# A decoder layer with routed experts on one core: h stays in SBUF, early experts' weights are split in the attention's drain, one block for both halves

**Profile.** How to read it: one execution, slowest core, us unless ns; L and a number is a source line. 1 busy time by engine, 2 the same in 40 slices (tenths; PEclk the granted TensorE clock), 3 DMA queues, 4 the chain that set the end, 5 groups by cost and what they waited for, 6 DMA issues and landing times. The chain is left out here.

```text
span 1038.0 us, 29227 instructions
## 1 busy us (share of the span) xinstructions
PE 878.0 (85%) x9549; PEld 639.0 (62%) x9550; DVE 713.2 (69%) x2266; ACT 556.2 (54%) x1097; POOL 566.8 (55%) x633
## 2 busy tenths in 40 slices
PE   1989979999898899998983059999999999998884
PEld 0444425565556555655652048889889899886773
DVE  7788568888887988888854448845455455465663
ACT  2555426777677677777773056634343343345553
POOL 6683104555666566666675234656656566553332
PEclk9999789999999999999996569999999999999998
DMA  5899922222433333333111257753323223255661
GB/s 163 257 297 289 257 72 64 74 75 74 74 74 79 79 73 75 75 74 74 44 38 31 81 175 208 185 130 47 54 42 50 51 45 50 43 128 179 183 200 21
DMA packets 109595, 111.24 MB, mean 107 GB/s; under 512 B 22570, under 2 KB 101674, under 8 KB 107405
## 3 DMA queue, kind: packets, MB, share of 16 engines
q1 hardware_dynamic: 92062, 86.22, 29.5%
q0 software_dynamic: 17408, 23.41, 12.3%
HBM read 58.40 MB, written 35.59 MB: 91 GB/s over the span
## 5 line engine op out<-in xcount | busy, mean ns | idle before, releaser
L838 DVE CUSTOM_DVE_ANT_0 junk<-psum,masks 128x384 bf16<-128x384 f32 (+1 forms) x512 | 259.5, 537 | 60.6 <-PE psum L1194 52.8
L745 ACT ACTIVATE probs<-psum 128x768 f32<-128x768 f32 (+1 forms) x256 | 200.6, 784 | 94.9 <-PE psum L1212 92.5
L1553 POOL DMA_INDIRECT out<-y,dst_row x71 | 135.9, 1914 | 181.1 <-DVE y L1638 101.5
L1743 PE MATMUL psum<-w,h 128*128 x1704 | 194.9, 274 | 5.1 <-issue 4.0
L1194 PE MATMUL psum<-ks,qz 112*128 112x384 f16 (+2 forms) x576 | 167.1, 312 | 22.7 <-DVE mx L838 19.7
L1743 PEld LDWEIGHTS psum<-w,h 128*128 128x128 f16 x1704 | 164.9, 98 | 27.1 <-issue 7.6
L1592 ACT ACTIVATE gel<-psum,b_col 128x256 f32<-128x256 f32 x224 | 92.5, 473 | 151.9 <-PE psum L1729 151.8
L1729 PE MATMUL psum<-xT_e,w 128*128 128x256 f16 x1344 | 153.3, 275 | 2.9 <-issue 1.6
L616 POOL TENSOR_SCALAR_AFFINE_SELECT probs<-probs 128x512 f32<-128x512 f32 x120 | 76.7, 639 | 126.3 <-ACT probs L745 125.8
L1729 PEld LDWEIGHTS psum<-xT_e,w 128*128 x1344 | 132.2, 99 | 19.6 <-issue 3.4
L1212 PE MATMUL psum<-qz,ks 113*128 113x256 f16 x736 | 123.3, 274 | 0.0
(11 more groups left out here) (183 smaller groups left out, 1278.7 us busy)
## 6 DMA issues: line engine op xcount, KB each, us to landing
ks<-w SPq DMA_DIRECT2D x15, 1024.0 KB, 4.8
ks<-w SPq DMA_DIRECT2D x24, 512.0 KB, 5.5
v_rows<-w SPq DMA_DIRECT2D x8, 544.0 KB, 5.0
vs<-v_rows SPq DMA_DIRECT2D x16, 272.0 KB, 5.4
w<-pe_tab SPq DMA_DIRECT2D x8, 512.0 KB, 5.5
h_rows<-w SPq DMA_DIRECT2D x8, 512.0 KB, 3.3
w<-w SPq DMA_DIRECT2D x8, 512.0 KB, 6.8
q_stack<-w SPq DMA_DIRECT2D x16, 256.0 KB, 4.9
```

What stands on the lines that cost most here:

```text
L745: a_.activation(probs[:, p % 4, 0:n, :, :].rearrange("p j a t -> p (j a t)"), flat_pt(p)[:, 0:n * TWO], ACT.Exp, scale=SCALE).then_inc(s_e ...
L838: v_.tensor_tensor_reduce(out=junk[:, s % 2, 0:width], in0=psum[:, s % 2, 0:width], in1=masks[:, at:at + width], scale=1.0, scalar=-3.0e38 ...
L1553: nc.gpsimd.indirect_dma_start(k.out, bass.IndirectOffsetOnAxis(dst_row[:, u, h:h + 1], 0), y[:, u % 2, h, :], None, compute_op=ALU.add).t ...
L1743: last = nc.tensor.matmul(ps, h16[:, r, hl, f, h * P:(h + 1) * P], k.w2_16[:, bass.ds(e * (FC * 2 * D) + (f * 2 + wl) * D, D)], start=(f = ...
```

**Timings so far.**

| | before |
|---|---|
| median of 3 runs | 1037.37 us |
| the profiled execution's own time | 1039.76 us |
| its span | 1038.0 us |
| TensorE matmul busy | 878.0 us (85%) |
| VectorE, GpSimd, ScalarE busy | 713.2, 566.8, 556.2 us |
| DRAM read and written | 58.40 and 35.59 MB |
| DMA: stores of h (8) and loads of early weight rows (8), each | 512.0 KB |
| span in 40 slices: TensorE | `1989979999898899898983059999999999998884` |
| granted TensorE clock | `9999789999999999999996569999999999999998` |
| DMA engines | `5899922222433333333111257753323223255661` |

**Reference program.**

```python
h = emb_table[x] + positional_encoding            # h: (2, 2048, 256)
xn = layernorm(h)
q, k, v = split_heads(xn @ Wqkv + bqkv)           # 16 heads of 16
# blocks of 128 queries see the block before, their own, the block after, within 128 tokens
scores = where(abs(kpos - qpos) <= 128, q @ k.T / sqrt(256), -1e30)
h = h + merge_heads(softmax(scores) @ v) @ Wout + bout
xn = layernorm(h)
gate = softmax(xn @ Wg + bg)                      # 8 experts
top_scores, top_idx = top_k(gate, 2)              # weights scaled to sum 1
for e in range(8):
    out += (gelu(xn @ W1[e] + b1[e]) @ W2[e] + b2[e]) * weight[e]
h = h + out
```

**Modification.**

- h of all 32 tiles is kept in SBUF (in room that later holds late experts' weights): the eight stores of h, the 32 loads of it and the waits for them are gone.
- The eight weight rows of experts 0 and 1 are no longer loaded and split in the first stage. They are loaded in the attention's steps 28 to 34 and split at given places of its drain; their landing buffer is the first stage's `xaT` and `qk16`.
- The scores and maxima of tiles 0 and 1 are started one group earlier, among the query and key projections of group 6, and end in group 7.
- The routing batches are five of 4 tiles, five of 2 and two of 1 (before: seven of 4, one of 3, one of 1); entries have three rings instead of two.
- Both halves are one block. Each engine runs on from the attention's program into the experts', and waits for semaphores (`attention_over`). The first late expert's rows are loaded after the first two gathers have landed and are split in slot 0's step; before, they were loaded ahead of the block's end and split ahead of slot 0.

```diff
+        attention, attention_over = attend(shared)
+        expert_work = experts(shared, attention_over)
+        with nc.Block() as block:
+            @block.sync
+            def _(sp):
+                attention.sp(sp)
+                expert_work.sp(sp)
...
-BATCHES = [(n * BATCH, BATCH) for n in range(FULL_BATCHES)] + [(TILES - BATCH, BATCH - 1), (TILES - 1, 1)]
+LARGE_BATCHES, PAIR_BATCHES = 5, 5
+BATCHES = [(n * BATCH, BATCH) for n in range(LARGE_BATCHES)]
+BATCHES += [(LARGE_BATCHES * BATCH + 2 * n, 2) for n in range(PAIR_BATCHES)] + [(TILES - 2, 1), (TILES - 1, 1)]
+EARLY_IN = {TILES - 4: (0,), TILES - 3: (1,), TILES - 2: (2,), TILES - 1: (3,), TILES + 1: (4, 5), TILES + 2: (6, 7)}
+EARLY_HI = {(TILES, 0): (0,), (TILES, 3): (1, 2), (TILES, 4): (3,), (TILES + 1, 1): (4,), (TILES + 1, 4): (5,),
+            (TILES + 2, 1): (6,), (TILES + 2, 6): (7,)}
+EARLY_LO = {(TILES, 3): (0,), (TILES, 4): (1,), (TILES, 5): (2,), (TILES + 1, 2): (3,), (TILES + 1, 4): (4,),
+            (TILES + 2, 0): (5,), (TILES + 2, 1): (6,), (TILES + 3, 6): (7,)}
...
-        ha = carve(2, GROUP, D, dt=F32)
+        h_all = carve(TILES, D, dt=F32)
...
             def body(t):
+                for n in EARLY_IN.get(t, ()):
+                    load_row(n)
...
-                if known(t):
-                    load_residual(t)
...
-                if g + 2 < GROUPS:
-                    store_h(g + 2)
-                if g + 2 < GROUPS:
-                    load_row(g + 2)
...
-            sp.wait_ge(s_tab, N_ORDER)
-            sp.wait_ge(s_pt, TILES * PAIRS)
-            first_late = sp.value_load(k.order_tab[0:1, 0:1], min_val=0, max_val=E - 1)
-            for r in range(WROWS):
-                sp.dma_start(*row_of_weights(k.w1, k.w2, weight_rows(k.ks), first_late, r)).then_inc(k.s_row[r], 16)
...
+                        if end == TILES - 3 and t == TILES + 2 and p == 1:
+                            scatter(n, range(count), range(TOPK))
+                        if end == TILES - 2 and t == TILES + 2 and p == 7:
+                            scatter(n, range(count), range(TOPK))
+                        if end == TILES - 1 and t == TILES + 3 and p == 7:
+                            scatter(n, range(count), range(TOPK))
...
                 for m in range(4):
                     project_qk(g, m)
+                    if g == GROUPS - 2:
+                        some_scores(0, 2 * m, 2)
...
+        def attention_over(eng, steps=N_TABLE):
+            eng.wait_ge(s_rank, len(BATCHES))
+            eng.wait_ge(s_warm, 1)
+            eng.wait_ge(s_ge, 2 * TILES)
+            eng.wait_ge(s_tab, steps)
+            for r in range(ENTRY_RINGS):
+                eng.wait_ge(s_sc1[r], entries_in_ring(r))
+            eng.wait_ge(s_h2o, TILES * 16)
...
-        block = ph.enter_context(nc.Block())
...
+            attention_over(sp, N_BIG_TABLE)
             for s in range(SLOTS):
+                if s == BIG:
+                    sp.wait_ge(s_tab, N_TABLE)
                 load(s // RING, s % RING)
                 if s % RING == RING - 1 and s // RING < LATE:
                     if s // RING == 0:
+                        for u in two:
+                            sp.wait_ge(s_x[u], HALVES * 16)
+                        sp.wait_ge(s_tab, N_ORDER)
+                    load_rows(s // RING)
+                    if s // RING == 0:
                         sp.dma_start(b2_all[:], k.b2.to_broadcast([P, E * D])).then_inc(s_b2, 16)
-                    else:
-                        load_rows(s // RING)
...
             def step(i, u):
                 s = i * RING + u
-                if is_late(i, u) and s:
+                if is_late(i, u):
                     rows_hi(s)
...
-            rows_hi(0)
+            attention_over(act)
             x_copy(0, 0)
...
+        def first_sources(dve):
+            attention_over(dve, N_ORDER)
+            for u in range(RING):
+                sources(dve, 0, u)
```

More of the change, by code:

```diff
@@ L138, in build, with _ @@
                         wo16=wo16, wout=wout, wqkv=wqkv, x_idx=x_idx, x_rows=x_rows)
-        attend(shared)
-        experts(shared)
-Shared = namedtuple("Shared", """b1 b1_col b2 base before bias3 biases emb h1_rows ident16 ident32 iota8 iota_e k_stack ks
+        attention, attention_over = attend(shared)
[5 more added lines that the diff above has]
+                expert_work.sp(sp)
+            @block.gpsimd
+            def _(pool):
+                attention.pool(pool)
+                expert_work.pool(pool)
+            @block.scalar
+            def _(act):
+                attention.act(act)
+                expert_work.act(act)
+            @block.vector
+            def _(dve):
+                attention.dve(dve, expert_work.first)
+                expert_work.dve(dve)
+            @block.tensor
+            def _(pe):
+                attention.pe(pe)
+                expert_work.pe(pe)
+Programs = namedtuple("Programs", "sp pool act dve pe first")
+Shared = namedtuple("Shared", """b1 b1_col b2 base before bias3 biases emb ident16 ident32 iota8 iota_e k_stack ks
     list_start lists mask_tab minus_half nc ones3 ones_sq order_tab out part_sel pe_tab psum psum16 q_stack region_base s_passed
-    s_row s_w_hi s_w_lo sem slot_iota slot_no slot_tab token_no token_of up_to upto v_rows valid_row w1 w1_16 w2 w2_16 wg wg16
+    s_row s_tab s_w_hi s_w_lo sem slot_iota slot_no slot_tab token_no token_of up_to upto v_rows valid_row w1 w1_16 w2 w2_16 wg wg16
     wo16 wout wqkv x_idx x_rows""")
@@ L231, in entries_before, with entries_in_ring @@
 def entries_before(n):
-    return sum(TOPK * 16 * count for m, (first, count) in enumerate(BATCHES) if m < n and m % 2 == n % 2)
+    return sum(TOPK * 16 * count for m, (first, count) in enumerate(BATCHES) if m < n and m % ENTRY_RINGS == n % ENTRY_RINGS)
+def entries_in_ring(r):
+    return sum(TOPK * 16 * count for m, (first, count) in enumerate(BATCHES) if m % ENTRY_RINGS == r)
+EARLY_IN = {TILES - 4: (0,), TILES - 3: (1,), TILES - 2: (2,), TILES - 1: (3,), TILES + 1: (4, 5), TILES + 2: (6, 7)}
[3 more added lines that the diff above has]
+            (TILES + 2, 0): (5,), (TILES + 2, 1): (6,), (TILES + 3, 6): (7,)}
 def attend(k):
@@ L299, in attend @@
         s_top, s_gi, s_bt = sem("top_eight"), sem("top_indices"), sem("batch_steps")
+        s_warm = sem("gelu_warmed")
         s_mem, s_rank, s_pos = sem("members_marked"), sem("ranks_made"), sem("positions_made")
-        s_sc1 = [sem(f"entries_scattered{r}") for r in range(2)]
+        s_sc1 = [sem(f"entries_scattered{r}") for r in range(ENTRY_RINGS)]
         s_po = sem("output_bank_zeroed")
         s_xo = [sem(f"x2_stored{r}") for r in range(2)]
-        s_tab = sem("slot_table_steps")
+        s_tab = k.s_tab
         def carve(*shape, dt):
@@ L421, in flat_pt, with run_sp @@
             return psum[:].rearrange("p b n -> p (b n)")[:, (2 + 2 * (p % 2)) * 512:(2 + 2 * (p % 2)) * 512 + 3 * 2 * P]
-        @block.sync
-        def _(sp):
+        def run_sp(sp):
             def load_keys(c):
@@ L580, in _, with run_pool @@
                 sp.wait_ge(s_xo[r], TILES // 2 * 16)
-        @block.gpsimd
-        def _(pool):
+        def run_pool(pool):
             g_ = nc.gpsimd
@@ L634, in body @@
                         end = first + count - 1
[L635 to L640, removed]
+                        if count == BATCH and p in (1, 2) and 0 <= t - 5 - end < count:
+                            scatter(n, (t - 5 - end,), (p - 1,))
+                        if count == 2 and end < TILES - 3 and p == 5 and 0 <= t - 4 - end < count:
+                            scatter(n, (t - 4 - end,), range(TOPK))
+                        if end == TILES - 3 and t == TILES + 2 and p == 1:
[3 more added lines that the diff above has]
+                        if end == TILES - 1 and t == TILES + 3 and p == 7:
                             scatter(n, range(count), range(TOPK))
@@ L698, in _, with run_act @@
             over_tiles(body)
-            for r in range(2):
-                pool.wait_ge(s_sc1[r], entries_before(len(BATCHES) + (len(BATCHES) + r) % 2))
+            for r in range(ENTRY_RINGS):
+                pool.wait_ge(s_sc1[r], entries_in_ring(r))
             pool.wait_ge(s_pad, 2 * HALVES * 16)
-        @block.scalar
-        def _(act):
+        def run_act(act):
             a_ = nc.scalar
@@ L763, in body @@
                         x_hi(t - 2)
+                    for n in EARLY_HI.get((t, p), ()):
+                        row_hi(n)
             def first_x_hi(g):
@@ L819, in _, with run_dve @@
                     v_copy(g)
-                for n in rows_in(g):
-                    row_hi(n)
             over_tiles(body)
-            a_.activation(warm[:], k.minus_half[:], ACT.Gelu_apprx_tanh)
-        @block.vector
-        def _(dve):
+            a_.activation(warm[:], k.minus_half[:], ACT.Gelu_apprx_tanh).then_inc(s_warm, 1)
+        def run_dve(dve, first_sources):
             v_ = nc.vector
```

(108 more changed lines are left out.)

115 lines of the change are left out of this document (48 added, 67 removed).

**After the run.** Faster: a run takes 1.3% less time than it did.

The changed kernel took 1022.24 us (median of four runs, 1019.81 to 1029.62) against 1035.56 us before beside it: ratio 0.9872, 95% interval 0.9840 to 0.9904. Measured again beside the first experiments it took 1026.73 us against 1036.81 us, ratio 0.9906, interval 0.9872 to 0.9939. So it is faster by 10 to 13 us. The profiled execution of the first measurement was the longest of its four, 1029.62 us.

The account below looks back on a forecast made before the run. The prediction took TensorE to bound the steady attention and steady slots, with gains only where TensorE waits. Its terms summed as 1037 - 5 - 9 - 15 + 8 = 1016 us, with a range of 1001 to 1029 us.

Parts of the forecast that it names:

- Handover: Last scatter to first list load: one block saves 11 us, four of eight last scatters leaving the tail 4 us more.
- Projections: Projection groups with full DMA engines: fewer 512 KB transfers and two fewer splits save 1 us per group, 5 us.
- scores: First score to first transposed score, 31 us: starting one group earlier fills most of the wait for maxima, 9 us saved.
- Drain: Attention's drain: eight added splits mostly fall into idle time, but late rows 6 and 7 hold up the last gate, 4 us lost.
- First late expert: Slot 0: the first late expert's rows are loaded and split in front of the first gelu, 4 us lost.

Follow-up runs that it names:

- the first experiments: The changed kernel run again without edit, beside three runs that each undo one part of the change; the unedited kernel took 1026.73 us, ratio 0.9906.

**Why the prediction came out as it did.**

The time, 1016 us forecast, came out at 1022 us, within its range; of the 21 us forecast 10 to 13 came. The main cause of the gain is the way from the last routing positions to the first list load, 23.4 us before and 6.8 after. About half of it is the end of the first block: in the kernel before, GpSimd's drain there, the time this engine took to close its part of the block, was 8.2 us, with every other engine already done. With two blocks put back alone the last scatter and the list load stood 13.2 us apart instead of 4.4, and the kernel took 1032.8 us instead of 1026.7. The other gain, 12.5 us ahead of the attention, was used up by two losses, 8.9 us in the attention's drain and 5.8 us in the first slot of the experts.

**Handover, 15 us forecast, 16.6 measured: right in size, without its make-up.** The forecast took 11 us for the one block instead of two, and 4 for four scatters less after the last positions. The rows: 11.5 us from the last scatter to the list load (15.9 to 4.4), and 5.1 us from the last positions to the last scatter (7.5 to 2.4); the scatters were not put back alone. The forecast did not say what fills the block's end. Of the 15.9 us, 6.5 were the landing of the last scatter, 8.6 the block's end, of which GpSimd's drain is 8.235, and 0.8 the way to the load; of the 4.4 us, 2.7 are the landing and 1.7 the rest. So some 4 us of the 11.5 came from the sooner landing, for which the forecast had no term: it put a landing at some 3 us throughout. Before, the last scatter was issued at 580.77 us among loads of 2 MB that began at 581.03; with two blocks and no such load near, GpSimd's drain began 2.9 us after it. What one block is worth shows best where slot 0 has its weight rows in time in both cases: 1027.4 us with two blocks, 1019.2 us with one, measured beside each other. The Trainium skill says in "Runtime: NRT & Kernel Launch", Instruction fetch mechanics, that "Branching breaks sequential prefetch" and that a taken branch whose target lies outside the window of two pages forces a fetch. If the change of blocks made such a branch, it cost nothing behind the barrier: SyncE's first instruction of the second block comes at 595.94 us, behind a barrier passed at 595.9.

**Projections, 5 us forecast, 12.5 measured; scores, 9 us forecast, none measured.** The step that failed is "Started one group earlier, most of that wait is filled: 9 us". With the scores back at their old places the attention started at 133.1 us, against 133.1 to 136.2 in six executions with the scores early and 148.7 before, and the kernel took 1023.4 us. Two things were wrong. The stretch between the first score and the first transposed score was read as 14 us of projections, 8 us of scores and 9 us of waits. The trace of the kernel before has TensorE busy in 24.5 of its 30.9 us, at a mean granted clock of 0.78, so only 6.4 us were waits.

```profile
core 0: us, PE busy (x) PEld busy (x) DVE busy (x) ACT busy (x) POOL busy (x), PEclk, DMA share, GB/s
117.72:148.66 30.94, 24.53 (x104) 10.93 (x105) 17.62 (x70) 6.67 (x10) 0.00 (x0) 0.78 0.45 134
```

And the wait for maxima was taken for a gap that other work could fill. The attention's first transposed score waits for a row of maxima that SyncE sends only behind the stores of the last projections, and the projections and the scores of the first two tiles stand in TensorE's line ahead of it in either order. Two executions with the clock at full speed through these projections show it: with the scores at their old places the last projection ended at 125.8 us and 7.3 us followed up to the first transposed score; with the scores early it ended at 129.4 us and 3.7 us followed. Both reached it at 133.1 us. That the changed kernel got there at 136.2 us goes with its granted clock, which was at half from 126 us on, with projections still to come. The two terms together were forecast at 14 us and came to 12.5, so the total hid the mistake; that was luck. What gave the 12.5 us was mainly work that left the stage: with the splits' work alone put back the attention started at 143.2 us, 7.0 us later than in the latest execution without it. With the eight stores of h alone put back it started at 137.7 us, 1.5 us later, though the DMA engines were full, which is what the forecast had argued from. The remaining 4 us, the weight rows' loads or parts acting together, were not told apart.

**Drain, 4 us lost by forecast, 8.9 measured.** The forecast had eight splits of weight rows entering the attention's drain, and put the loss down to this: "rows 6 and 7 are loaded late and hold up the last gate: 4 us". The mechanism was right, the size was not. That of the splits "most fall into idle time" holds: with four of the rows split at later places, and all eight still split in the drain, it took 25.2 us against 24.7 before. (Two of VectorE's eight splits had stood in the drain before, so six and not eight entered it.) What was mis-sized are the waits. Weight rows 4 and 6 were asked for just ahead of their splits, and ScalarE idled 5.1 and 5.7 us until they had landed; the wait for row 4 was not in the forecast. Behind ScalarE stood VectorE's ranks of the routing, and behind these TensorE's transpose of the last tile. The Trainium skill says in "PSUM — Partial Sum Buffer", Engine vs sequencer instructions, that the queues of ScalarE, VectorE and GpSimd are strict FIFO; the trace agrees, with those 5.1 and 5.7 us. Without the waits the kernel took 1018.1 us, 8.6 us less.

**First late expert, 4 us lost by forecast, 5.8 measured.** Its rows were loaded behind the first gathers and stood ahead of the first gelu: 21.0 us from the first product to the second instead of 15.2. Loaded right behind the lists they cost nothing there (14.5 us), and the kernel took 1019.2 us. This loss is also what the one block paid with: with two blocks and those rows loaded ahead of the block's end the kernel took 1027.4 us, in relation to the kernel before the same as the changed kernel (ratios 0.9902 and 0.9906). So as it was written the one block gained nothing over two blocks with that early load; there the gain came from the start (14.6 us sooner) and from fewer last scatters and their sooner landing (8.5 us), less 8.2 us in the drain.

**What to carry to other kernels.**

Ahead of merging or splitting a program, read the events at the end of its blocks engine by engine: one engine's drain can be almost the whole price, 8.2 of the 8.6 us that the end of the block took before, and a wait for that engine's last transfer comes ahead of it. Then see which engine would end the block without that drain, since the drain costs only what goes beyond it. Work put into a drain or a start is free only if its inputs are there when its turn comes, since everything behind it on that engine waits with it; ask for the data a step sooner or do the work a step later. A wait seen on one engine is no gap to fill when the stage's end hangs on something else: find first what released the next stage's first instruction. And sum up a stretch from its busy time and its granted clock before calling the rest a wait.

**What was not expected of the hardware.**

GpSimd's drain at the end of the first of two blocks took 8.235 us in the kernel before and in both runs with two blocks, to the nanosecond; those of VectorE, TensorE and SyncE took 0.22 us or less, ScalarE's 2.2 to 3.1 us. The length is not GpSimd's own: at the end of the program its drain took 4.62 to 4.64 us in all ten traces. What sets it stays open. The changed kernel's last events on GpSimd:

```profile
L139 POOLq COMPARE_BRANCH  x1: 41/41/41, 1022.9 to 1022.9; - x1
L139 POOLq DRAIN  x1: 4644/4644/4644, 1023.0 to 1023.0; - x1
```

A scatter of 128 small entries landed in 2.4 to 2.9 us when it was the last and no large load was near it, and in 6.5 us when loads of 2 MB were issued within a microsecond of it. One load of 512 KB went with the same: in the changed kernel a scatter issued at 515.15 us, 0.2 us ahead of a weight row's load, landed after 6.6 us.

The same code ran with TensorE's granted clock at half from 126 to 136 us in one execution and at full speed from 124 to 132 us in another, and the attention started at 136.2 and 133.1 us.
